# A graph layer on one core: x read into the accumulator, bias in a table's first values, window bounds by TensorE, one-hots compared out of PSUM

**Profiler page.** One profiled execution on the slowest core, in us unless ns is written; L12 is line 12 of the kernel. 1 busy time (PEld: TensorE's weight loads), 2 busy tenths in 40 slices (PEclk: granted clock), 3 DMA queues, 4 the chain that ended last, 5 costly groups with the idle time before them and its releaser, 6 DMA issues.

```text
span 2077.1 us, 44348 instructions
## 1 busy us (share of the span) xinstructions
PE 1737.6 (84%) x14437; PEld 1541.0 (74%) x14437; DVE 1775.3 (85%) x4543; ACT 1085.2 (52%) x2584; POOL 1660.6 (80%) x999
## 2 busy tenths in 40 slices
PE   3588888888888898888888888888898888889871
PEld 2477777877777787777777877777787777778761
DVE  7689888888888898888888888888888888888754
ACT  3455555555555555555555555555555555555520
POOL 4288888888888888888888888888888888888881
PEclk9799999999999999999999999999999999999975
DMA  8755555555555555555555555555555555555437
GB/s 224 237 93 93 83 85 90 76 90 86 82 84 92 82 85 85 84 92 83 83 85 90 76 93 85 83 91 83 82 77 93 83 83 94 82 75 86 56 35 255
DMA packets 302226, 196.94 MB, mean 95 GB/s; under 512 B 111012, under 2 KB 268981, under 8 KB 301480
## 3 DMA queue, kind: packets, MB, share of 16 engines
q0 software_dynamic: 139968, 63.11, 32.7%
q1 hardware_dynamic: 157132, 116.60, 21.1%
q10 hardware_dynamic: 4890, 14.29, 1.9%
HBM read 114.20 MB, written 80.31 MB: 94 GB/s over the span
## 4 chain that ended last, share of the span: by engine, by line
PE 49%; DVE 20%; DMA 11%; issue 10%; POOL 7%; ACT 1%; SPq 1%; ACTq 0%; POOLq 0%; DVEq 0%
PE Mr_ps L1101 14%; PE Or_ps L1111 12%; DMA table<-area_g,index 9%; DVE area_x L865 8%; PE R_ps L1078 7%; POOL table L691 7%; PE Ys_ps L1053 6%; PE Ms_ps L1043 6%; DVE OH L851 2%; PE TC_ps L1092 2%; DVE xb_sb L873 2%; DVE area_x L856 2%; DVE rank L837 1%; DVE area_g L793 1%; DMA area_g<-table 1%
## 5 line engine op out<-in xcount | busy, mean ns | idle before, releaser
L691 POOL DMA_INDIRECT table<-area_g,index x972 | 1636.8, 1684 | 359.6 <-issue 222.2
L1101 PE MATMUL Mr_ps<-area_x 125*128 125x128 f32 x3136 | 471.9, 289 | 207.4 <-DVE area_x L865 204.2
L1101 PEld LDWEIGHTS Mr_ps<-area_x 125*128 125x128 f32 x3136 | 391.9, 193 | 304.4 <-DVE area_x L865 291.1
L873 DVE TENSOR_TENSOR xb_sb<-xb_sb,Or_ps 128x384 f32<-128x384 f32 (+1 forms) x480 | 281.8, 587 | 233.3 <-PE Or_ps L1111 229.6
L1111 PE MATMUL Or_ps<-G_r,area_x 128*128 128x128 f32 x3136 | 446.4, 281 | 16.1 <-DVE xb_sb L873 16.1
L865 DVE SCALAR_TENSOR_TENSOR area_x<-ramp,area_x 125x128 f32<-125x128 f32 x1568 | 451.7, 346 | 0.0
L1078 PE MATMUL R_ps<-OH,pay 128*101 128x512 bf16 (+1 forms) x1920 | 439.4, 337 | 3.2 <-DVE OH L851 2.4
L578 ACT COPY area_x<-Mr_ps 128x384 f32<-128x384 f32 (+1 forms) x480 | 244.1, 508 | 337.1 <-PE Mr_ps L1101 330.8
L1111 PEld LDWEIGHTS Or_ps<-G_r,area_x 128*128 128x128 f32 x3136 | 393.5, 194 | 18.6 <-issue 18.6
L851 DVE TENSOR_SCALAR OH<-wide,pos,valid 128x1226 bf16<-128x1226 f16 x640 | 391.3, 612 | 0.1
L549 ACT COPY area_g<-Ys_ps 128x387 f32<-128x387 f32 x324 | 156.3, 482 | 400.4 <-DMA table<-area_g,index 318.8
(11 more groups left out here) (114 smaller groups left out, 1017.6 us busy)
## 6 DMA issues: line engine op xcount, KB each, us to landing
src_bc<-src_by_chunk_rows SPq DMA_DIRECT2D x162, 384.0 KB
ea_s<-in_edge_attr_dram SPq DMA_DIRECT2D x162, 96.0 KB
table<-area_g,index POOLq DMA_INDIRECT x972
ea_r<-in_edge_attr_dram SPq DMA_DIRECT2D x32, 320.0 KB
table<-zeros ACTq DMA_DIRECT2D x3, 3136.0 KB, 15.5
G_s<-g_rows SPq DMA_DIRECT2D x162, 32.0 KB, 3.6
area_h<-table SPq DMA_DIRECT2D x7, 448.0 KB, 8.2
area_x<-table SPq DMA_DIRECT2D x7, 448.0 KB, 9.3
```

The lines of the kernel that those rows point to most:

```text
L691: pool.indirect_dma_start(tables[r], bass.IndirectOffsetOnAxis(index[:, s, k:k + 1], 0), rows[:, s, k, 0:F], None, bounds_check=bound, oob ...
L873: dve.tensor_tensor(xb_sb[:, h0:h0 + k, :], xb_sb[:, h0:h0 + k, :], Or_ps[:, 0:k * P].rearrange("p (k c) -> p k c", c=P), ALU.add).then_in ...
L1101: last = pe.matmul(Mr_ps[:, i * P:(i + 1) * P], XT[0:SLOTS, (par + s) % 2, h0 + i - HIS[s], 0:P], LW[0:SLOTS, (par + 1 + j) % 2, i, :], st ...
```

**Old kernel.**

- median of 3 runs: 2072.11 us (2068.8 to 2074.93)
- profiled execution: time, span: 2078.99 us, 2077.1 us
- busy: PE, DVE, POOL, ACT: 1737.6 (84%), 1775.3 (85%), 1660.6 (80%), 1085.2 us (52%)
- L691 POOL DMA_INDIRECT, the scatters: 972, 1636.8 us, mean 1684 ns
- L856 DVE, dst one-hots of a step: 160, 180.8 us, mean 1130 ns
- L668 POOL, x plus bias: 4, 13.8 us
- 0 to 60 us: DMA share of its 16 engines: 0.84, 238 GB/s

**Reference program.**

```python
def _L0_gnn_ref(x, row, col, norm, edge_attr, W, b):
    msg_x = norm[:, None] * x[col]
    agg = jax.ops.segment_sum(msg_x, row, num_segments=N_NODES)
    msg_e = norm[:, None] * edge_attr
    agg_e = jax.ops.segment_sum(msg_e, row, num_segments=N_NODES)
    return jnp.concatenate([agg, agg_e], axis=1) @ W + b

h = jnp.maximum(_layernorm(x, axis=-1), 0.0)
x = x + _L0_gnn_ref(h, src, dst, edge_weight, edge_attr_32, L0_gnn_W, L0_gnn_b)
```

**Modification.** x is loaded into the accumulator `xb_sb` itself, GpSimd's addition of the bias is gone, and the bias is what the first table is filled with. ScalarE takes the negative mean and the root. The bounds are no longer stored in DRAM and read back by all partitions: VectorE multiplies them into diagonals and TensorE spreads them by a product with ones. The dst one-hots (`make_D`) compare against TC_ps in PSUM instead of ScalarE's copy in SBUF, and the semaphore D_set, raised when they are made, replaces T_set in front of the TensorE work that writes TC_ps next. ScalarE's copy of TC_ps stays.

```diff
-        x_sb = area_x[:].rearrange("p (t f) -> p t f", f=F)
+        x_sb = xb_sb
+        ends_ps = [TC_ps[:, 0:3 * P], R_ps[:, 2 * 512:2 * 512 + 3 * P]]
+        diag = area_x[:, 0:6 * P].rearrange("p (a c) -> p a c", c=P)
+        ones_f = area_x[:, 6 * P:7 * P]
...
-            sp.wait_ge(ends_set, 2)
-            for a in range(2):
-                sp.dma_start(ends_dram[a, 0:P].unsqueeze(1), ends[:, a, 0:1]).then_inc(ends_out, 16)
-                sp.dma_start(ends_dram[a, P:P + NG].rearrange("(p r) -> p r", r=2), ends[0:HALF_NG, a, 1:3]).then_inc(ends_out, 16)
...
-            sp.wait_ge(ends_out, 64)
-            sp.dma_start(ends_bc[:].rearrange("p a g -> p (a g)"), ends_dram.rearrange("a g -> (a g)").partition_broadcast(P)).then_inc(ends_in, 16)
...
-            def clear_table(r):
+            def start_table(r):
+
+                if r == 0:
+                    act.wait_ge(b_rows_set, 1)
+                    flat = tables[r].rearrange("n f -> (n f)").rearrange("(p h c) -> p h c", p=P, h=NT // 7)
+                    act.dma_start(flat, b_rows[:].rearrange("p t f -> p (t f)").unsqueeze(1).to_broadcast([P, NT // 7, 7 * F])).then_inc(table_set[r], 16)
+                    return
...
+            def roots(i):
+
+                t0, t1 = cuts[i], cuts[i + 1]
+                act.wait_ge(mean_set, i + 1)
+                act.activation(minus_mean[:, t0:t1], mv[:, t0:t1, 0], ACT.Copy, scale=-1.0).then_inc(minus_set, 1)
+                act.activation(sigma[:, t0:t1], mv[:, t0:t1, 1], ACT.Sqrt, bias=eps[:, 0:1]).then_inc(sigma_set, 1)
...
-                if q == 4:
-                    clear_table(1)
+                if q == 2:
+                    start_table(1)
...
-            for i in range(4):
-                if i == 1:
-                    pool.wait_ge(src_in, 48)
-                    for r in range(2):
-                        last = pool.tensor_copy(src_by_chunk[:, r, :].rearrange("g (k j) -> g k j", k=CH), src_g[:, r, :].rearrange("g (j k) -> g k j", k=CH))
-                    last.then_inc(by_chunk_set, 1)
-                pool.wait_ge(x_in[i], loads_x(i))
-                t0, t1 = cuts[i], cuts[i + 1]
-                last = pool.tensor_tensor(xb_sb[:, t0:t1, :], x_sb[:, t0:t1, :], b_sb[:].unsqueeze(1).to_broadcast([P, t1 - t0, F]), ALU.add)
-            last.then_inc(x_bias_set, 1)
+            pool.tensor_copy(b_rows[:], b_sb[:].unsqueeze(1).to_broadcast([P, 7, F])).then_inc(b_rows_set, 1)
+            pool.wait_ge(src_in, 48)
+            for r in range(2):
+                last = pool.tensor_copy(src_by_chunk[:, r, :].rearrange("g (k j) -> g k j", k=CH), src_g[:, r, :].rearrange("g (j k) -> g k j", k=CH))
+            last.then_inc(by_chunk_set, 1)
...
+            def spread_ends():
+
+                dve.wait_ge(dst_in, 64)
+                for a, op in enumerate((ALU.min, ALU.max)):
+                    dve.tensor_reduce(ends[:, a, 0:1], dst_r[:], AX.X, op)
+                    last = dve.tensor_reduce(ends[0:HALF_NG, a, 1:3], dst_s[:], AX.X, op)
+                small(last)
+                dve.tensor_copy(ends_f[:, :, 0:1], ends[:, :, 0:1])
+                small(dve.tensor_copy(ends_f[0:HALF_NG, :, 1:3], ends[0:HALF_NG, :, 1:3]))
+                dve.tensor_tensor(diag[:], ident[:].unsqueeze(1).to_broadcast([P, 6, P]),
+                                  ends_f[:].rearrange("p a c -> p (a c)").unsqueeze(2).to_broadcast([P, 6, P]), ALU.mult).then_inc(diag_set, 1)
...
                 dve.wait_ge(T_set, n * STEPS + s + 1)
                 dve.tensor_tensor(XT[0:SLOTS, xs, 0:h, 0:WIN_R], ramp[0:SLOTS, 0:WIN_R].unsqueeze(1).to_broadcast([SLOTS, h, WIN_R]),
-                                  XT[0:SLOTS, xs, 0:h, WIN_R + V:WIN_R + V + 1].to_broadcast([SLOTS, h, WIN_R]), ALU.is_equal)
+                                  TC_ps[0:SLOTS, 0:h * TC].rearrange("p (h c) -> p h c", c=TC)[:, :, V:V + 1].to_broadcast([SLOTS, h, WIN_R]), ALU.is_equal).then_inc(D_set, 1)
...
+                if q == 3:
+                    pe.wait_ge(diag_set, 1)
+                    for a in range(2):
+                        pe.matmul(ends_ps[a], ones_f, diag[:, 3 * a:3 * a + 3, :].rearrange("p a c -> p (a c)"), start=True, stop=True).then_inc(ends_ready, 1)
...
                 if not (isinstance(n, int) and n == 0):
-                    pe.wait_ge(T_set, n * STEPS + s + 1)
+                    pe.wait_ge(D_set, n * STEPS + s + 1)
                 after(pe, picked_set, m * 3 + h)
...
-                pe.wait_ge(T_set, n * STEPS + s)
+                pe.wait_ge(D_set, n * STEPS + s)
```

More of the change, by code:

```diff
@@ L70, in gnn_kernel @@
     src_dram = nc.dram_tensor("src_by_chunk_rows", (NG * GROUP,), F32).ap()
-    ends_dram = nc.dram_tensor("ends_of_parts", (2, P + NG), I32).ap()
     ctx = ExitStack()
@@ L116, in gnn_kernel @@
         xb_sb = sb("xb_sb", [P, NT, F], F32)
+        x_sb = xb_sb
         b_sb = sb("b_sb", [P, F], F32)
+        b_rows = sb("b_rows", [P, 7, F], F32)
+        eps = sb("eps", [P, 1], F32)
         wx_sb = sb("wx_sb", [F, F], F32)
@@ L131, in gnn_kernel @@
         ends = sb("ends", [P, 2, 3], I32)
-        ends_bc = sb("ends_bc", [P, 2, P + NG], I32)
+        ends_f = sb("ends_f", [P, 2, 3], F32)
         base0 = sb("base0", [P, BASES], F32)
@@ L213, in gnn_kernel @@
         ends_set = sem("ends_set")
-        ends_out = sem("ends_out")
-        ends_in = sem("ends_in")
         chain = sem("chain")
@@ L221, in gnn_kernel @@
         w_out = sem("w_out")
-        x_bias_set = sem("x_bias_set")
+        b_rows_set = sem("b_rows_set")
+        minus_set = sem("minus_set")
+        diag_set = sem("diag_set")
+        ends_ready = sem("ends_ready")
         slots_set = sem("slots_set")
@@ L225, in gnn_kernel @@
         mean_set = sem("mean_set")
-        var_set = sem("var_set")
         h_set = sem("h_set")
@@ L279, in gnn_kernel @@
         T_set = sem("T_set")
+        D_set = sem("D_set")
         LW_set = sem("LW_set")
@@ L284, in gnn_kernel @@
         O_added = sem("O_added")
-        CONSTS = 9
+        CONSTS = 10
         AFTER = 3
@@ L295, in gnn_kernel @@
                   (OH_set, PE_CH * TURNS), (R_ready, PE_CH * TURNS), (SL_set, STEPS * TURNS),
-                  (T_ready, STEPS * (TURNS + 1)), (T_set, STEPS * (TURNS + 1)),
+                  (T_ready, STEPS * (TURNS + 1)), (T_set, STEPS * (TURNS + 1)), (D_set, STEPS * (TURNS + 1)),
                   *((s, NB * (TURNS + 1)) for s in (LW_set, Mr_ready, Mr_set, O_ready, O_added))]
@@ L406, in _ @@
             load_edges(0, 0)
+            sp.wait_ge(zeros_set, 1)
+            sp.dma_start(g_dram[NP:NP + P, :], zeros[:, 0:F]).then_inc(g_out, 16)
+            load_edge_weights()
+            load_edges(1, 1)
+            load_redges(1, 1)
             sp.wait_ge(by_chunk_set, 1)
             sp.dma_start(src_dram.rearrange("(g c) -> g c", c=2 * GROUP), src_by_chunk.rearrange("g r c -> g (r c)")).then_inc(by_chunk_out, 16)
-            sp.wait_ge(ends_set, 2)
-            for a in range(2):
-                sp.dma_start(ends_dram[a, 0:P].unsqueeze(1), ends[:, a, 0:1]).then_inc(ends_out, 16)
-                sp.dma_start(ends_dram[a, P:P + NG].rearrange("(p r) -> p r", r=2), ends[0:HALF_NG, a, 1:3]).then_inc(ends_out, 16)
-            sp.wait_ge(zeros_set, 1)
-            sp.dma_start(g_dram[NP:NP + P, :], zeros[:, 0:F]).then_inc(g_out, 16)
-            sp.wait_ge(ends_out, 64)
-            sp.dma_start(ends_bc[:].rearrange("p a g -> p (a g)"), ends_dram.rearrange("a g -> (a g)").partition_broadcast(P)).then_inc(ends_in, 16)
-            load_edge_weights()
-            load_edges(1, 1)
             sp.wait_ge(by_chunk_out, 16)
@@ L421, in _ @@
             load_sources(1, 1)
-            load_redges(1, 1)
-            load_edges(2, 2)
             for i in range(4):
@@ L458, in head @@
                     for s in range(STEPS):
-                        if not main or s > 2:
+                        if not main or s > 1:
                             load_edges(s, s)
@@ L492, in _ @@
             act.dma_start(w_last[None, 0:PAD], zeros[0:1, 0:PAD]).then_inc(w_out, 16)
-            def clear_table(r):
+            def start_table(r):
[4 more added lines that the diff above has]
+                    return
                 flat = tables[r].rearrange("n f -> (n f)").rearrange("(p h c) -> p h c", p=P, h=8)
                 act.dma_start(flat, zeros[:].unsqueeze(1).to_broadcast([P, 8, ZCOL])).then_inc(table_set[r], 16)
+            def roots(i):
[3 more added lines that the diff above has]
+                act.activation(sigma[:, t0:t1], mv[:, t0:t1, 1], ACT.Sqrt, bias=eps[:, 0:1]).then_inc(sigma_set, 1)
             def make_h(q):
                 t0, t1 = q * QUAD, min(q * QUAD + QUAD, NT)
-                act.wait_ge(mean_set, part_of(q) + 1)
+                act.wait_ge(minus_set, part_of(q) + 1)
                 for t in range(t0, t1):
@@ L510, in copy_hT @@
```

(57 more changed lines are left out.)

**After the run.** The edit saved 0.78% of the run time.

The changed kernel takes 2055.17 us (median of 5 runs, 2051.52 to 2061.34) against 2072.11 us: a ratio of 0.9922, 95% interval [0.9903, 0.9941], 17 us less. The forecast was 37 us less, 30 of them in the main part and 7 at the start.

What follows compares the result with a forecast made beforehand. The prediction took GpSimd's issue of the scatters to set the pace of the main stretch. It summed 2072 - 30 (main stretch) - 7 (start) = 2035 us, between 2008 and 2062, with a chance of 0.85 of faster.

Steps and rivals of the forecast that it cites:

- GpSimd's scatters set the pace: Main stretch: issue of 972 scatters, mean 1684 ns plus a gap of about 0.31 us, makes about 1940 us.
- The one-hots' part of the stretch should go: Main stretch: dst one-hots read from PSUM no longer lengthen scatters, removing 35 to 55 us of 140 us stretch.
- 30 us are gained by it: Main stretch: 30 us counted from the 35 to 55 us, some returning as waits for the previous scatter to the same table.
- ScalarE's 296 us of waiting says that this chain has room: Main stretch: counting matmuls now also wait for the one-hots; ScalarE's 296 us wait for scatters was taken as room.
- 7 us of the 12 at the start: Start: 12.35 us VectorE operation during GpSimd's bias addition; 7 us counted, as g stores still share DMA engines with table fills.
- The strongest way to end slower: TensorE and VectorE loop: new wait adds 0.4 us in each of 160 steps, about 2090 us; chance of slower 0.08.

**Why the prediction was wrong.**

The direction held, faster, and 2055 us lies in the range. That is in part luck: of the sum 2072 - 30 - 7 (30 us in the main part, 7 at the start) both terms were wrong, in opposite directions. The main cause of the 17 us is the start: the first scatter starts 15.1 us sooner (73.1 instead of 88.2 us). Two more traces agree: with the one-hots out of PSUM as the only change it starts at 89.5 us, and with them alone taken back from the changed kernel at 74.9. The main part gives almost nothing, some 2 us in the medians.

**"GpSimd's scatters set the pace" failed.** The argument was that GpSimd had no gaps beyond 0.31 us, never waited long for an index, and that ScalarE waited 296 us for scatters. With every sixth scatter left out GpSimd got idle time and waited 199 us for indexes, and the turns stayed at 59.4 us. So something else needs 59.5 us a turn. The chain of waits of the changed kernel, 59% TensorE and 21% VectorE, names the loop in which VectorE's one-hots wait for products and TensorE waits for one-hots; no run shortened that loop, so this last step is read from the chain and not shown. That GpSimd had no gaps did not make it the pace. In the changed kernel's trace it is late, and grows later: the time from the end of an index operation to the first scatter that uses it is 17.9 us in the second turn, later mostly near 19.8, 21.6 and 25.7. Only when the ring of rows is used up does ScalarE wait for a scatter, first at 1522 us; until then no engine of the loop waits for a scatter, and the turns have the same median of 59.5 us as those behind.

**"The one-hots' part of the stretch should go" was right, "30 us are gained by it" was not.** The stretch is the time by which scatters are longer than an undisturbed one, 135 us in all before. The part of it that began under the one-hots by dst, which the change takes out of PSUM, was put at 35 to 55 us; in the trace of before it is 24.0, and under the changed one-hots it fell to 0.2. But the total only went from 135 to 130, since the scatters now began under other operations that hold them, 22 us under the one-hots H of the count alone, at the same place of nearly each turn. With the one-hots out of PSUM as the only change the kernel took 2072.94 us, ratio 1.0017 [1.0002, 1.0033]; with them alone taken back from the changed kernel 2054.47 us, ratio 0.9952 [0.9937, 0.9967], against 0.9922 [0.9903, 0.9941] of the whole change. The prediction did allow for some of it to return, but as waits for the previous scatter to a table; those stayed, 59 us before and 54 after.

**"ScalarE's 296 us of waiting says that this chain has room" was misread.** These 296 us became 75 while the turns stayed at 59.5 us, and the wait for TensorE's product at the same place rose from 56 to 200. A wait that is merely exchanged for another was no room, and no loss either.

**"7 us of the 12 at the start" was too small, and the reason given was half.** The held-up VectorE operation of 12.35 us was really on the chain, and it was GpSimd's addition that held it. But with these additions moved behind the making of g, and nothing else changed, the kernel took 2074.29 us: without the hold-up the trip of the bounds through DRAM, 28 us beside the table fills, became the next wait. In the old kernel the hold-up kept the fills back until 36.4 us, and the trip was over at 39.2. The change removes both. With the additions put back into the changed kernel, the bounds still on TensorE, the first scatter starts 11.3 us sooner than before; without the additions, 15.1. In the kernel before, with only the table fills issued early, it started 2.6 us sooner, and the time stayed (ratio 0.9997). The term was set at 7 of the 12 because the stores of g share the DMA engines with the fills; but the fills had been waiting for the same hold-up, and moved from 36 and 42 us to 17 and 20. The first two now run through the stretch from 30 to 40 us in which the DMA engines had been at a share of 0.30, and had landed by 41.6 us, before the first store of g. How much of the 11.3 us belongs to the negative mean of tiles 4 to 15 (of 128 rows of x), which the returned additions no longer hold up, was not isolated.

**The strongest way to end slower did not come.** It was that TensorE's new wait for the one-hots (D_set) stretches each step by 0.4 us, to about 2090 us. The kernel before with these one-hots and this wait alone took 0.02 to 0.33% longer, 7 us at most.

**What to carry to other kernels.**

An engine without gaps is not proven to set the pace: give it less to do, and look whether the period of the loop changes, before a cost on it is counted as time. When two long waits at a start run side by side, taking one away can lengthen the other; look for what would be waiting next, and where its transfers will then fall. What was held up by a stall (here table fills) moves with it, so a contention seen after the stall may be gone together with it.

**What the runs showed of the hardware.**

A scatter's issue by GpSimd is held when it begins under a VectorE comparison whose two operands are both in SBUF, until about the end of that operation (2.44 and 2.36 us instead of 1.55), and not when one operand is in PSUM (44 scatters, 0.2 us in all). In the trace of before, 48 scatters began under the one-hots with more than 0.145 us of them left, and each was longer by what was left less 0.13 us, to within 0.015. The other way round, three GpSimd additions in a row held a VectorE operation of 0.17 us for 12.35 us. The Trainium skill, "SBUF — State Buffer", section "Who interferes with whom", says that a VectorE instruction with two SBUF inputs contends with a GpSimd instruction that reads SBUF, and one with at most one SBUF input, outside certain modes, does not. These traces agree for the comparisons. OH (one tensor and two values per partition) and the operations that the additions held read one tensor in SBUF; by the page it would depend on their mode, which no row here shows.

`make_LW`, whose two tensors also lie in SBUF, looks like an exception: 269 scatters of the changed kernel began under it, with 0.03 us of stretch each on the mean. But it lasts only 0.345 us. 166 of these scatters began with at most 0.145 us of it left, and 56 in its first 0.03 us and were not held; of the other 47, 44 were held, by 0.02 to 0.29 us.

Unexpected was that the stretch is no fixed sum. In the eight traces with all scatters it lay between 123 and 135 us, whichever operations held them. An estimate from the rows: 30 scatters of 1.545 us with gaps of 0.305 make 55.5 us, which leaves 4 us of a turn of 59.5, about 130 us in 32 turns. That the operations which hold the scatters keep them in step with the turn would explain it, but was not tested.
